# Second attention: the row maximum subtracted by 32-row products, four of them side by side at the start of the scores

## The edit

The product that subtracts the maximum shrinks from 64 rows to 32. The row of ones in the tile `ONE` is now at partitions 0, 32, 64 and 96 (two more memsets), and ScalarE copies the 64 rows with the maxima twice, to either half of `MX`, in two instructions on 64 partitions each. For key tiles 0 and 1 the four products (two tiles, two heads) take the four quarters of the array and go to four banks; they now stand first and open the sums. For key tiles 2 and 3 they still close the sums, two side by side (rows 0 to 31 and 32 to 63). The wait for `recip_done` moves from part 0 to part 1.

```diff
@@ -1015,15 +1015,27 @@
                     last = nc.tensor.transpose(bT[:, qt * P:(qt + 1) * P], NM[i % 2][:, qt, :], IDENT)
                 last.then_inc(nm_turned, 1)
 
-            def scores_b(i, part, steps=range(4)):
+            def subtract_max(i, tiles):
+
+                for k, kt in enumerate(tiles):
+                    n = k if kt < 2 else 0
+                    q0 = min(kt * P, 2 * P)
+                    at = 2 * P if kt == 3 else 0
+                    for h in R:
+                        row = slice(n * DB + h * 32, n * DB + (h + 1) * 32)
+                        last = nc.tensor.matmul((bL if kt else bS)[:, h, at:at + N - q0], ONE[row, :], MX[i % 2][row, q0:N],
+                                                start=(kt < 2), stop=(kt > 1), skip_group_check=True)
+                return last
+
+            def scores_b(i, part, steps=range(3)):
                 r = i % 3
                 if part == 1:
                     pe.wait_ge(b_lo, 2 * i + 2)
-                    pe.wait_ge(max_in, i + 1)
+                    pe.wait_ge(max_in, 2 * i + 2)
                     wait(pe, b_exp, 3 * i)
-                elif part == 0:
                     wait(pe, recip_done, i - 1)
-                else:
+                    subtract_max(i, (1, 0))
+                elif part == 2:
                     pe.wait_ge(b_exp, 3 * i + 1)
                 to = bS if part == 0 else bL
                 for kt in (part,) if part < 2 else (2, 3):
@@ -1031,14 +1043,15 @@
                     at = 2 * P if kt == 3 else 0
                     keys = slice(kt * P, (kt + 1) * P)
                     for step in steps:
-                        k, q = ((KH, QH), (KH, QL), (KL, QH), (None, None))[step]
+                        k, q = ((KH, QH), (KH, QL), (KL, QH))[step]
                         for h in R:
                             row = slice(h * DB, (h + 1) * DB)
-                            weights = ONE[row, :] if k is None else k[r][row, keys]
-                            moving = MX[i % 2][row, q0:N] if k is None else q[r][row, q0:N]
-                            last = nc.tensor.matmul(to[:, h, at:at + N - q0], weights, moving, start=(step == 0 and kt < 3),
-                                                    stop=(step == 3), skip_group_check=True)
-                if 3 in steps:
+                            last = nc.tensor.matmul(to[:, h, at:at + N - q0], k[r][row, keys], q[r][row, q0:N],
+                                                    start=(step == 0 and kt == 2), stop=(step == 2 and kt < 2),
+                                                    skip_group_check=True)
+                if part == 2:
+                    last = subtract_max(i, (2, 3))
+                if 2 in steps:
                     last.then_inc(st_filled, 1)
 
             def pv_b(i, kt):
@@ -1181,7 +1194,7 @@
             pe.wait_ge(F.xt_hi, F.count(0, 1))
             pe.wait_ge(masks_set, 9)
             pe.wait_ge(halves_in, 64)
-            pe.wait_ge(ones_set, 3)
+            pe.wait_ge(ones_set, 5)
             project_b(0, 0)
             project_b(0, 1)
             project_b(1, 0)
@@ -1200,7 +1213,7 @@
                 scores_b(i, 0, range(0, 2))
                 if nxt:
                     smax_unit(i + 1, 1)
-                scores_b(i, 0, range(2, 4))
+                scores_b(i, 0, range(2, 3))
                 scores_b(i, 2)
                 if nxt:
                     smax_unit(i + 1, 2)
@@ -1359,7 +1372,8 @@
 
                 act.wait_ge(nm_turned, i + 1)
                 wait(act, st_filled, 3 * (i - 1))
-                nc.scalar.activation(MX[i % 2], bT, ACT.Copy).then_inc(max_in, 1)
+                for copy in R:
+                    nc.scalar.activation(MX[i % 2][copy * DB:(copy + 1) * DB], bT[0:DB, :], ACT.Copy).then_inc(max_in, 1)
 
             def exp_b(i, part):
                 act.wait_ge(st_filled, 3 * i + (2, 1, 3)[part])
@@ -1639,7 +1653,9 @@
                 nc.vector.memset(ONE.bitcast(F32), 0.0).then_inc(ones_set, 1)
                 dve.wait_ge(ones_set, 1)
                 for h in R:
-                    nc.vector.memset(ONE[h * DB:h * DB + 1].bitcast(F32), 1.0).then_inc(ones_set, 1)
+                    for copy in R:
+                        row = copy * DB + h * 32
+                        nc.vector.memset(ONE[row:row + 1].bitcast(F32), 1.0).then_inc(ones_set, 1)
 
             def low_b(i, qk):
                 dst, hi, bias = ((QL, QH, "bq"), (KL, KH, "bk"))[qk]
@@ -1652,7 +1668,7 @@
                 if part == 0:
                     wait(dve, nm_turned, i - 1)
                 src = max_banks(i, part)
-                to = NM[i % 2][:].rearrange("p t (h n) -> p t h n", h=2)
+                to = NM[i % 2][:, :, 0:DB].rearrange("p t (h n) -> p t h n", h=2)
                 if part == 0:
                     nc.vector.tensor_reduce(to[:, 0, :, 0], src[:, :, 0:P], AX.X, ALU.max, negate=True)
                     last = nc.vector.tensor_reduce(to[:, 1, :, 0], src[:, :, 2 * P:N], AX.X, ALU.max, negate=True)
```

## What the kernel has to compute

```python
x = x + attn_a(layernorm(x))          # 16 heads of width 8
x = x + ffn(layernorm(x))             # quantised weights, SiLU
x = x + attn_b(layernorm(x))          # the block of the change
x = x + ffn(layernorm(x))

def attn_b(residual, Wq, Wk, Wv, Wo, bq, bk, bv, bo):
    q = einsum('bsd,hda->bhsa', residual, Wq) + bq      # likewise k, v
    scores = einsum('bhsa,bhta->bhst', q, k) / sqrt(64)
    masked = where(tril, scores, -100000.0)
    pattern = softmax(masked, axis=-1)
    z = einsum('bhst,bhta->bhsa', pattern, v)
    return einsum('bsha,had->bsd', z, Wo) + bo
```

## Baseline

| | |
|---|---|
| time, median of 3 runs | 213.41 us (213.1 to 213.6) |
| the profiled execution's own time | 213.02 us |
| its span, slowest core (all cores) | 211.3 us (210.2 to 211.3) |
| PE, TensorE matmul, busy | 196.5 us (93%), 1755 instructions |
| PEld, TensorE weight load, busy | 126.1 us (60%) |
| DVE, VectorE, busy | 137.0 us (65%) |
| ACT, ScalarE, busy | 127.8 us (61%), 223 instructions |
| POOL, GpSimd, busy | 112.4 us (53%) |
| TensorE's granted clock | full speed in all of the span |

### Profiler output for the unedited kernel

One profiled execution on the slowest core, in us unless ns is written; L12 is line 12 of the kernel. 1 busy time (PEld: TensorE's weight loads), 2 busy tenths in 40 slices (PEclk: granted clock), 3 DMA queues, 4 the chain that ended last, 5 costly groups with the idle time before them and its releaser, 6 DMA issues.

```text
span 211.3 us, 4691 instructions; the slowest of 8 cores (210.2 to 211.3 us)
## 1 busy us (share of the span) xinstructions
PE 196.5 (93%) x1755; PEld 126.1 (60%) x1755; DVE 137.0 (65%) x298; ACT 127.8 (61%) x223; POOL 112.4 (53%) x156
## 2 busy tenths in 40 slices
PE   6999989999989899988989989999999999999993
PEld 6854544433443454447956747666766767657893
DVE  2989999868978664406539555565575676456651
ACT  2249959786875659690765746366747466481080
POOL 6363763997970005902520591839576686870370
PEclk9999999999999999999999999999999999999999
DMA  6999600000001000000000000335161615240001
GB/s 143 273 250 288 235 12 0 5 0 0 3 10 28 3 3 0 0 5 5 0 0 0 3 0 0 24 29 37 17 46 11 43 14 40 23 32 5 0 0 53
DMA packets 9095, 8.65 MB, mean 41 GB/s; under 512 B 1136, under 2 KB 7408, under 8 KB 8944
## 3 DMA queue, kind: packets, MB, share of 16 engines
q1 hardware_dynamic: 9072, 8.35, 22.0%
HBM read 6.31 MB, written 0.26 MB: 31 GB/s over the span
## 4 chain that ended last, share of the span: by engine, by line
PE 63%; DVE 15%; ACT 9%; issue 5%; POOL 4%; DMA 2%; ACTq 0%; DVEq 0%; POOLq 0%
PE bank L1039 8%; PE bank L844 6%; PE bank L1051 5%; PE bank L782 5%; PE bank L834 4%; PE bank L993 4%; DVE a_neg_max L1542 4%; PE bank L923 3%; PE bank L730 2%; PE bank L721 2%; ACT a_probs L1305 2%; PE bank L1015 2%; PE bank L1063 2%; POOL a_probs L636 2%; PE bank L967 2%
## 5 line engine op out<-in xcount | busy, mean ns | idle before, releaser
L1542 DVE TENSOR_REDUCE a_neg_max<-bank 128x1 f32<-128x512 f32 x64 | 40.8, 684 | 7.6 <-PE bank L782 7.4
L1305 ACT ACTIVATE a_probs<-bank 128x1024 f32<-128x1024 f32 x32 | 32.5, 1026 | 12.9 <-PE bank L834 12.6
L1372 ACT ACTIVATE a_probs<-bank 128x1024 f32<-128x1024 f32 (+1 forms) x24 | 22.9, 956 | 13.4 <-PE bank L1039 13.3
L607 POOL TENSOR_TENSOR f_rstd<-f_var,minus_half 128x2 f32<-128x2 f32 x8 | 5.5, 704 | 37.1 <-DVE f_var L1586 37.1
L1660 DVE TENSOR_REDUCE a_neg_max<-bank 128x2 f32<-128x768 f32 (+1 forms) x16 | 17.5, 1092 | 11.1 <-PE bank L1005 11.1
L636 POOL TENSOR_SCALAR_AFFINE_SELECT a_probs<-a_probs 128x256 f32<-128x256 f32 (+1 forms) x24 | 11.9, 514 | 20.5 <-ACT a_probs L1372 20.5
L1051 PE MATMUL bank<-a_probs,x_all 128*64 128x512 f32 (+3 forms) x128 | 19.9, 442 | 0.6 <-POOL a_probs L636 0.6
L844 PE MATMUL bank<-a_probs,a_v_stack 128*32 128x512 f32 x128 | 17.9, 604 | 0.8 <-ACT a_probs L1305 0.8
L652 POOL TENSOR_TENSOR a_probs<-a_probs 128x512 f32<-128x512 f32 (+1 forms) x14 | 15.4, 1099 | 1.6
L1051 PEld LDWEIGHTS bank<-a_probs,x_all 128*64 128x64 f32 x128 | 8.1, 136 | 10.4 <-issue 7.7
L1039 PE MATMUL bank<-b_k,b_k 64*128 64x256 f32 (+2 forms) x88 | 13.9, 319 | 0.0
(11 more groups left out here) (223 smaller groups left out, 510.9 us busy)
## 6 DMA issues: line engine op xcount, KB each, us to landing
a_probs<-b_recip_den SPq DMA_DIRECT2D x48, 32.0 KB, 3.3
x_all<-in_x_all SPq DMA_DIRECT2D x4, 256.0 KB, 4.0
x_all<-in_x_all SPq DMA_DIRECT2D x2, 512.0 KB, 9.9
b_raw<-in_wqk_b SPq DMA_DIRECT2D x1, 1024.0 KB, 13.4
wide_consts<-in_wide SPq DMA_DIRECT2D x1, 704.0 KB, 10.4
fc_q<-in_fc_q SPq DMA_DIRECT2D x2, 256.0 KB, 12.7
b_raw<-in_wv_b SPq DMA_DIRECT2D x1, 512.0 KB, 11.3
b_wo<-in_wo SPq DMA_DIRECT2D x1, 512.0 KB, 11.9
```

What stands on the lines that cost most here:

```text
L1305: nc.scalar.activation(PR[kt][:, a:a + HALF + 1:HALF, :], score_slot(n), ACT.Exp, scale=SCALE_A).then_inc(exp_done, 1)
L1372: nc.scalar.activation(to, src, ACT.Exp, scale=SCALE_B).then_inc(b_exp, 1)
L1542: nc.vector.tensor_reduce(NMW[g % 2][:, qt, 32 * p:32 * p + 1], pM[n % 3][:], AX.X, ALU.max, negate=True)\
```

## On the chip

The kernel now needs 2.7% more time.

The changed kernel takes 219.38 us (median; 218.97 to 219.51) and the kernel before, timed beside it, 213.41 us (213.1 to 213.75). The ratio is 1.0267, with a 95% interval of 1.0249 to 1.0286, or about 5.97 us more.

What follows compares the result with a forecast made beforehand. The prediction took TensorE to bound the second attention, with ScalarE and VectorE between the first pairs. Gain -1.2, second copy +1.95 and changes of rows +5.2 gave about +5.9, or 219.3 us; it forecast 218.3, range 213.6 to 220.3.

Steps and rivals of the forecast that it cites:

- The price of a change of rows: On TensorE, between 64-row and 32-row products: 0.20 us each, four a pair, 5.2 us in all; rival: costs nothing, 214.2 us.
- The gain: On TensorE, four products side by side save 0.17 us a pair, seven times on the path: 1.2 us.
- The loss of a later pair: On TensorE, four changes of rows at 0.20 us less the 0.17 saved: 0.63 us a pair.
- The ScalarE term: Second copy of the maxima delays the next projection: 0.50 us between pairs three times, 0.45 ahead of pair 0, 1.95 in all.
- The two ends: First pair bears TensorE's whole loss, 0.63 us; at the end, pair 6 loses some 0.4 and pair 7's tail follows GpSimd.
- the tail of pair 7: End of the last pair: said to hang on GpSimd, so TensorE's gain counts seven times, not there.
- the sum of 219.3 us: Whole kernel: gain, second copy and changes of rows added, -1.2 + 1.95 + 5.2, about +5.9 us.
- The likeliest case: Whole kernel: 218.3 us, below the sum, since some changes of rows may hide behind waits; slower 0.72.

## Afterwards

### Why the prediction was right: TensorE pays for each change of rows, and ScalarE for the second copy

**The main cause.** Of the 5.97 us that the change costs (213.41 to 219.38), about two thirds are TensorE's changes between products that use 64 rows of the array and products that use 32, and about a third is ScalarE's second copy of the maxima. With all products at 64 rows and the rest of the change left in, the kernel took 215.01 us, 0.75% over the kernel before instead of 2.67%. With one copy on 128 partitions and the rest left in (key tile 0 then gets no maxima), it took 216.61 us, 1.53% over. With both taken out it took 213.30 us beside 213.52 for the kernel before. In the eight pairs of heads, which became 5.7 us longer with the change, 64 rows took 3.9 us off, one copy 2.0 us, and both together 5.9 us.

In what follows the length of a pair is the distance from its transposes of maxima to those of the next pair, and a later pair is one of pairs 4 to 6.

**The price of a change of rows was right.** The prediction took it from changes of another kind, between products that use the whole array and 64-row ones, where the first product took 0.43 us instead of 0.23. It reckoned 0.20 us for each, four a pair. The runs show the same price for 64 to 32 rows and back. With 64-row products for key tiles 2 and 3 alone, which makes two changes fewer, a later pair was 0.39 us shorter (10.30 to 9.91). With the products that subtract the maximum of key tile 2 moved ahead of the score products of tile 3, which makes two changes more with the same products, it was 0.41 us longer (10.30 to 10.71). That is 0.20 us for one. The Trainium skill, "TensorEngine Tiling (Array Packing)", section "Key Properties", says that changing the tiling mode, and not just the tile, drains TensorE. The traces agree that such a change costs time, 0.20 us each, also where just the number of rows changes; they don't show the drain itself.

**The gain was there, somewhat larger than reckoned, and was eaten on the spot.** The prediction put what four products side by side save at 0.17 us a pair. With 32-row products for key tiles 0 and 1 alone a later pair took 9.91 us, and with none 9.74, so that two changes less the saving cost 0.17 us. At 0.39 us for two changes the saving is about 0.22 us. But the block of four took 0.44 us, and the same four as two 64-row pairs 0.46: the way into 32 rows costs about what the packing saves, and the way out costs 0.20 on top. For key tiles 2 and 3 nothing was saved, as those products ran two by two before and after, and 0.39 us a pair were paid.

**The loss of a later pair was put somewhat too high.** The prediction's terms give four times 0.20 less 0.17, or 0.63 us a pair; the later pairs became 0.53 us longer (9.77 to 10.30). Of the 0.10 between them, some 0.05 is the larger saving, 0.02 the four changes at 0.78 instead of 0.80, and 0.03 the new order of the products by itself: with 64 rows and one copy in the new order a later pair took 9.74 us.

It would be easy to read another cause out of the waits. In the kernel before, TensorE's weight load waited for VectorE's first reduction of maxima, before the second group of products for the next maxima, and little for ScalarE's exponential:

```profile
PEld bank L993 <- DVE a_neg_max L1658: 2.0, 6, 0.3
...
PEld bank L1039 <- ACT a_probs L1372: 0.4, 1, 0.4
```

The numbers are the us in total, how often, and the longest. The first of these waits is gone in the changed kernel, and one could think that TensorE's loss fell into it. But with all products at 64 rows, where no change between 64 and 32 rows slows TensorE, it is nearly gone too, and a wait for the exponential stands in its place:

```profile
PEld bank L1048 <- ACT a_probs L1385: 1.7, 8, 0.6
...
PEld bank L993 <- DVE a_neg_max L1671: 0.5, 3, 0.2
```

So it is the new order that trades one wait for the other, and the pair gets just 0.03 us shorter by it.

**The ScalarE term was right in place and size.** It was put at 0.50 us in three places and 0.45 ahead of the first pair, 1.95 in all. With one copy instead of two, four steps became shorter, from pair 0 to pair 4, by 0.55, 0.49, 0.49 and 0.50 us, 2.03 in all, and the later ones by nothing (10.30 to 10.31, 10.29 to 10.29). The copy on 64 partitions took 592 ns and that on 128 had taken 600. This fits the rate that the Trainium skill, "ScalarE: Activation LUTs", section "What ACT_TABLE_LOAD costs", gives, one element a cycle in each lane: what counts is the 512 columns, and not how many partitions work.

**The two ends were read wrongly.** The prediction gave the first pair the whole loss of TensorE, 0.63 us. Against the kernel with all products at 64 rows it was 0.29: TensorE waits 0.7 us there for the copies of the maxima, and with the opening block alone at 32 rows the step was just 0.03 us longer (7.09 to 7.12). And the prediction let the tail of pair 7 hang on GpSimd, so that neither a gain nor a loss of TensorE would count there, and gave pair 6 some 0.4 us of changes. In fact the last two steps grew by 0.53 and 0.31 us, 0.84 in all, where the prediction's terms give 0.2. The chain of waits of the kernel before did pass over GpSimd from 178.9 to 185.6 us:

```profile
178.91 0.64 POOL a_probs L636
...
181.07 2.33 POOL a_probs L644
...
184.90 0.74 POOL a_probs L652
...
185.70 0.41 issue
186.11 0.59 ACT a_probs L1388
```

But GpSimd did not hold ScalarE up there. It was done at 185.64, and the copy on ScalarE that it seems to release started at 186.11. Until then ScalarE was busy with exponentials, and these had waited for TensorE:

```profile
184.27 1.95 ACT L1372 ACTIVATE a_probs<-bank 128x768 f32<-128x768 f32 x2 [1.88 <-PE bank L1039]
```

So the end hung on TensorE's scores and ScalarE's exponentials already in the kernel before, and GpSimd was near them but earlier. In the same place the chain of the changed kernel goes by TensorE and ScalarE:

```profile
186.20 2.30 PE bank L1064 x16
188.51 0.43 PE bank L1026 x3
188.94 0.74 PE bank L1049 x6
...
189.70 0.82 ACT a_probs L1386
190.52 0.04 issue
190.57 0.99 PE bank L1049 x12
191.55 0.45 PE bank L1026 x4
...
192.03 1.03 ACT a_probs L1386
```

**Why the sum was so near.** The changes less the gain were put at 4.0 us and measured 3.9: the first pair and the ones behind it lost less than reckoned, and the last two more. The second copy was put at 1.95 and measured 2.0; the new order, which had no term of its own, gave back some 0.2. That these misses nearly cancel, and so the sum of 219.3 us lay so near to 219.38, is luck. The likeliest case had been put at 218.3 us, lower than the sum, on the thought that some changes might hide behind waits. That happened in the first pair, by about 0.3 us, and the last two pairs made up for it.

### What to carry to other kernels

A smaller product that may run beside others is only worth its saving if it stands among products of the same tile shape: count the changes of shape that it brings, price each at what the trace shows for the first product behind such a change (0.20 us here), and set that against what side-by-side running saves (about 0.22 us here). Splitting a copy over partitions into two instructions doubles its time on the engine, and what it then delays is whatever stands next in that engine's queue, so ask what waits for that. Where a chain of waits passes over another engine and comes back with an idle piece (0.41 us of "issue" here), look at what the engine behind it was doing just then: it may still have been busy with other work, and then the detour is not what holds it up. A wait that is gone in the slower kernel has not shown that it took up a part of the loss: look whether it is gone too where the loss is taken out.

### What the runs showed of the hardware

The rows of the kernel before that priced a change were of changes between 64 and 128 rows, and it was open whether one between 64 and 32 costs as much. It does, to within 0.01 us, in both directions: 0.19 us going in and 0.20 coming out by the chain (0.43 against 0.24 and 0.23 for the same products), and 0.20 by the length of a pair. ScalarE's copy of 512 columns took as long on 64 partitions (592 ns) as on 128 (600 ns).
